# Layer norms of a Flamingo-style stack: centring on TensorE, squares on ScalarE, one scaling for each batch

## What was changed

TensorE turns a tile by a matmul with a constant matrix, the identity less 1/128, in place of the transpose, so that the tile arrives centred. ScalarE squares each centred tile from PSUM with a running sum along the features, with epsilon in its bias, and writes the variance of the tile's tokens; its squared output goes to XN, where the scaling overwrites it. VectorE's statistics (`bn_stats`, `bn_aggr`, one `tensor_scalar`) fall away, and its scalings, one per tile, become one `tensor_tensor` over all tiles of a lane. TensorE waits for all tiles of a lane before it turns them back. The constant is made on VectorE at the start; the tanh of the gates moves behind the first squares. Filler counts are unchanged.

```diff
+        centre_sb = sb("centre_sb", [P, P])
+        norm_eps = sb("norm_eps", [P, 2])
 ...
             def pe_norm_in(pe, name, j, src, warm=None):
                 for t in range(norm_tiles(name)):
-                    last = nc.tensor.transpose(norm_bank(name, j, 3)[:, t * P:(t + 1) * P], src[:, t * P:(t + 1) * P], ident)
+                    last = nc.tensor.matmul(norm_bank(name, j, 3)[:, t * P:(t + 1) * P], src[:, t * P:(t + 1) * P],
+                                            centre_sb[:, :], start=True, stop=True)
 ...
             def pe_norm_out(pe, name, j):
-                if in_attention(name, j):
-                    pe.wait_ge(norm_xn, norm_tile(name, j, NT - 1))
+                pe.wait_ge(norm_xn, norm_tile(name, j, norm_tiles(name) - 1))
                 for t in range(norm_tiles(name)):
-                    pe.wait_ge(norm_xn, norm_tile(name, j, t))
                     last = nc.tensor.transpose(norm_bank(name, j, 2)[:, t * P:(t + 1) * P], XN[j][:, t, :], ident)
 ...
-            def dve_norm_stats(dve, ch, name, j):
...
+            def act_norm_squares(act, name, j):
+                twice = name == "l2_lat"
+                act.wait_ge(norm_in, norm(name, j))
+                for t in range(norm_tiles(name)):
+                    last = nc.scalar.activation(XN[j][:, t, :], norm_bank(name, j, 3)[:, t * P:(t + 1) * P], ACT.Square,
+                                                bias=norm_eps[:, 1:2] if twice else norm_eps[:, 0:1],
+                                                scale=((1.0 + EPS if twice else 1.0) / P) ** 0.5,
+                                                accum_out=var[j][:, t:t + 1])
+                last.then_inc(norm_var, 1)
 ...
             def dve_norm_scale(dve, name, j):
+                n = norm_tiles(name)
                 dve.wait_ge(norm_rstd, norm(name, j))
-                for t in range(norm_tiles(name)):
-                    nc.vector.tensor_scalar(XN[j][:, t, :], norm_bank(name, j, 3)[:, t * P:(t + 1) * P],
-                                            mv[j][:, t, 0:1], rstd[j][:, t:t + 1],
-                                            ALU.subtract, ALU.mult).then_inc(norm_xn, 1)
+                nc.vector.tensor_tensor(XN[j][:, 0:n, :],
+                                        norm_bank(name, j, 3)[:, 0:n * P].rearrange("p (t f) -> p t f", f=P),
+                                        rstd[j][:, 0:n].unsqueeze(2).to_broadcast([P, n, P]), ALU.mult)\
+                    .then_inc(norm_xn, n)
 ...
+            def act_norm(act, name, buf, g=None, b=None):
+                for j in lanes_of(name):
+                    act_norm_squares(act, name, j)
+                act_norm_out(act, name, buf, g, b)
 ...
             def l1_attn_act(act):
                 for j in range(J):
+                    act_norm_squares(act, "l1_in", j)
+                for j in range(J):
                     act.wait_ge(l1_prod, l1_p("kv", j))
                     nc.scalar.activation(k_feat[j], bank(j, 0)[:, 0:S2], ACT.Copy).then_inc(l1_act, 1)
...
         @block.vector
         def _(dve):
+            dve.wait_ge(ident_in, 16)
+            nc.vector.tensor_scalar(centre_sb[:, :], ident, 1.0 / P, None, ALU.subtract).then_inc(setup_consts, 1)
```

More of the change, by code:

```diff
@@ L184, in flamingo_kernel @@
         ctxT = [sb(f"ctxT{j}", [P, S2]) for j in range(J)]
-        stats = [sb(f"stats{j}", [P, NT, 6]) for j in range(J)]
-        mv = [sb(f"mv{j}", [P, NT, 2]) for j in range(J)]
         var = [sb(f"var{j}", [P, NT]) for j in range(J)]
         minus_half = sb("minus_half", [P, NT])
+        centre_sb = sb("centre_sb", [P, P])
+        norm_eps = sb("norm_eps", [P, 2])
         rstd = [sb(f"rstd{j}", [P, NT]) for j in range(J)]
@@ L216, in flamingo_kernel @@
         setup_act = sem("setup_act")
-        setup_pool = sem("setup_pool")
+        setup_consts = sem("setup_consts")
         setup_most = sem("setup_most")
@@ L335, in pe_norm_out @@
             def pe_norm_out(pe, name, j):
-                if in_attention(name, j):
-                    pe.wait_ge(norm_xn, norm_tile(name, j, NT - 1))
+                pe.wait_ge(norm_xn, norm_tile(name, j, norm_tiles(name) - 1))
                 for t in range(norm_tiles(name)):
-                    pe.wait_ge(norm_xn, norm_tile(name, j, t))
                     last = nc.tensor.transpose(norm_bank(name, j, 2)[:, t * P:(t + 1) * P], XN[j][:, t, :], ident)
                 last.then_inc(norm_out, 1)
-            def dve_norm_stats(dve, ch, name, j):
-                n = norm_tiles(name)
[L345 to L359, removed]
@@ L361, in dve_norm_scale @@
-            def dve_norm_scale(dve, name, j):
-                dve.wait_ge(norm_rstd, norm(name, j))
-                for t in range(norm_tiles(name)):
-                    nc.vector.tensor_scalar(XN[j][:, t, :], norm_bank(name, j, 3)[:, t * P:(t + 1) * P],
-                                            mv[j][:, t, 0:1], rstd[j][:, t:t + 1],
-                                            ALU.subtract, ALU.mult).then_inc(norm_xn, 1)
-            def dve_norm(dve, ch, name):
-                for j in lanes_of(name):
-                    dve_norm_stats(dve, ch, name, j)
+            def act_norm_squares(act, name, j):
[7 more added lines that the diff above has]
+                last.then_inc(norm_var, 1)
@@ L371, in dve_norm, with dve_norm_scale @@
+            def dve_norm_scale(dve, name, j):
+                n = norm_tiles(name)
+                dve.wait_ge(norm_rstd, norm(name, j))
+                nc.vector.tensor_tensor(XN[j][:, 0:n, :],
+                                        norm_bank(name, j, 3)[:, 0:n * P].rearrange("p (t f) -> p t f", f=P),
+                                        rstd[j][:, 0:n].unsqueeze(2).to_broadcast([P, n, P]), ALU.mult)\
+                    .then_inc(norm_xn, n)
+            def dve_norm(dve, name):
                 for j in lanes_of(name):
@@ L379, in pool_norm, with act_norm_out @@
                         .then_inc(norm_rstd, 1)
-            def act_norm(act, name, buf, g=None, b=None, lanes=None):
+            def act_norm(act, name, buf, g=None, b=None):
+                for j in lanes_of(name):
+                    act_norm_squares(act, name, j)
+                act_norm_out(act, name, buf, g, b)
+            def act_norm_out(act, name, buf, g=None, b=None, lanes=None):
                 for j in lanes or lanes_of(name):
@@ L680, in l0_attn_act @@
             def l0_attn_act(act):
-                act_norm(act, "l0_in", FA)
+                for j in range(J):
+                    act_norm_squares(act, "l0_in", j)
+                if r == 0:
+                    act.wait_ge(loaded, 16 * len(FIRST_LOADS))
+                    nc.scalar.activation(tg_sb[:, :], gates_sb[:, :], ACT.Tanh).then_inc(setup_act, 1)
+                act_norm_out(act, "l0_in", FA)
                 for j in range(J):
@@ L705, in l0_attn_dve @@
             def l0_attn_dve(dve, ch):
-                for j in range(J):
-                    dve_norm_stats(dve, ch, "l0_in", j)
                 if r == 0:
@@ L721, in l0_attn_dve @@
                                                    ALU.add, ALU.add).then_inc(l0_dve, 1)
-                dve_norm(dve, ch, "l0_1")
+                dve_norm(dve, "l0_1")
                 def keys_values(j):
@@ L737, in l0_attn_dve @@
                                                    ALU.add, ALU.add).then_inc(l0_dve, 1)
-                dve_norm(dve, ch, "l0_2")
+                dve_norm(dve, "l0_2")
                 for j in range(J):
@@ L742, in l0_attn_dve @@
                                                    ALU.add, ALU.add).then_inc(l0_dve, 1)
-                dve_norm(dve, ch, "l0_3")
+                dve_norm(dve, "l0_3")
                 for j in range(J):
@@ L968, in l0_moe_dve @@
             def l0_moe_dve(dve, ch):
-                dve_norm(dve, ch, "l0_moe")
+                dve_norm(dve, "l0_moe")
                 dve.wait_ge(l0m_prod, l0m_p("gate", J - 1))
@@ L1085, in l1_attn_act @@
                 for j in range(J):
+                    act_norm_squares(act, "l1_in", j)
+                for j in range(J):
                     act.wait_ge(l1_prod, l1_p("kv", j))
                     nc.scalar.activation(k_feat[j], bank(j, 0)[:, 0:S2], ACT.Copy).then_inc(l1_act, 1)
-                act_norm(act, "l1_in", FA, lanes=(0,))
-                att_act(act, "l1", 1.0 / float(P) ** 0.5, lambda: act_norm(act, "l1_in", FA, lanes=(1,)),
-                        {9: lambda: l1_heads_act(act, OWN)} if LAST else {})
+                act_norm_out(act, "l1_in", FA, lanes=(0,))
+                att_act(act, "l1", 1.0 / float(P) ** 0.5, lambda: act_norm_out(act, "l1_in", FA, lanes=(1,)),
+                        {9: lambda: l1_heads_act(act, OWN),
+                         12: lambda: act_norm_squares(act, "l1_moe", OWN)} if LAST else {})
                 if LAST:
                     l1_heads_act(act, OTHER)
-                    act_norm(act, "l1_moe", FA, lanes=(OWN,))
```

(45 more changed lines are left out.)

## What the kernel has to compute

```python
def _layernorm(x, axis=-1, eps=1e-05):
    m = jnp.mean(x, axis=axis, keepdims=True)
    v = jnp.var(x, axis=axis, keepdims=True)
    return (x - m) / jnp.sqrt(v + eps)

x = x + jnp.tanh(g_xattn[0]) * _L0_xattn_ref(_layernorm(x, axis=-1), ctx_1024, ...)
x = x + jnp.tanh(g_ffn[0]) * _L0_ffn_ref(_layernorm(x, axis=-1), ...)
...
```

## Baseline

| | before |
|---|---|
| time, median of 3 runs | 769.28 us |
| profiled execution, own time | 767.71 us |
| its span, slowest core (core 6) | 765.9 us |
| TensorE busy | 652.2 us (85%) |
| VectorE busy | 416.0 us (54%) |
| ScalarE busy | 249.5 us (33%) |
| GpSimd busy | 164.1 us (21%) |
| chain that ended last | TensorE 61%, VectorE 22%, issue 6%, GpSimd 5%, ScalarE 4% |
| granted TensorE clock, cores | 0.942 to 0.951 of full speed |

### One profiled run, no edit

How to read it: one execution, slowest core, us unless ns; L and a number is a source line. 1 busy time by engine, 2 the same in 40 slices (tenths; PEclk the granted TensorE clock), 3 DMA queues, 4 the chain that set the end, 5 groups by cost and what they waited for, 6 DMA issues and landing times.

```text
span 765.9 us, 7234 instructions; the slowest of 8 cores (756.6 to 765.9 us)
## 1 busy us (share of the span) xinstructions
PE 652.2 (85%) x2551; PEld 316.1 (41%) x2565; DVE 416.0 (54%) x1068; ACT 249.5 (33%) x405; POOL 164.1 (21%) x169
## 2 busy tenths in 40 slices
PE   5869969996879869969996968998999978999765
PEld 3444423354545444523354534443442243343433
DVE  3863782468946863682468960533522464443642
ACT  1243142213531353152213532433546521221412
POOL 1141231012432141231012440000038810000010
PEclk9999998999979999999999986999879999999988
DMA  8993000000002000000000000000000000000000
GB/s 198 283 276 76 0 1 0 1 1 1 0 1 49 1 0 1 1 0 0 0 1 1 1 0 1 0 0 1 0 1 0 2 1 0 0 1 0 0 1 7
DMA packets 18644, 17.41 MB, mean 23 GB/s; under 512 B 8563, under 2 KB 15376, under 8 KB 18480
## 3 DMA queue, kind: packets, MB, share of 16 engines
q1 hardware_dynamic: 18608, 16.95, 8.4%
HBM read 16.82 MB, written 0.13 MB: 22 GB/s over the span
## 4 chain that ended last, share of the span: by engine, by line
PE 61%; DVE 22%; issue 6%; POOL 5%; ACT 4%; DMA 1%; SPq 1%; POOLq 0%; DVEq 0%; ACTq 0%
PE psum L1205 4%; PE psum L934 4%; PE psum L1220 4%; PE psum L905 4%; PE psum L321 3%; PE psum L340 3%; DVE arena L577 3%; PE psum L521 3%; PE psum L906 3%; PE psum L1848 3%; PE psum L1849 3%; PE psum L1856 3%; DVE arena L589 3%; PE psum L507 3%; DVE arena L578 2%
## 5 line engine op out<-in xcount | busy, mean ns | idle before, releaser
L378 POOL TENSOR_TENSOR rstd<-var,minus_half 128x4 f32<-128x4 f32 (+1 forms) x41 | 37.3, 909 | 383.5 <-DVE var L358 363.3
L603 POOL TENSOR_TENSOR arena<-arena 128x616 f32<-128x616 f32 x48 | 58.1, 1215 | 96.5 <-DVE arena L592 96.5
L507 PE MATMUL psum<-consts_sb,arena 128*128 128x128 f32 x240 | 37.9, 291 | 28.9 <-POOL arena L603 25.4
L321 PE MATMUL psum<-picks_sb 128*128 128x512 bf16 x211 | 57.3, 421 | 1.0 <-issue 0.4
L547 ACT ACTIVATE arena<-arena 128x616 f32<-128x616 f32 x48 | 34.4, 717 | 64.1 <-DVE arena L578 64.1
L364 DVE TENSOR_SCALAR XN<-psum,mv,rstd 128x128 f32<-128x128 f32 x138 | 46.7, 402 | 4.5 <-POOL rstd L378 4.2
L1726 POOL TENSOR_TENSOR arena<-arena 128x512 f32<-128x512 f32 (+1 forms) x32 | 39.6, 1273 | 34.3 <-ACT arena L1633 34.3
L507 PEld LDWEIGHTS psum<-consts_sb,arena 128*128 128x128 f32 x240 | 27.4, 146 | 46.4 <-POOL arena L603 42.6
L347 DVE BATCH_NORM_STATS2 stats<-psum 128x6 f32<-128x128 f32 x138 | 31.2, 285 | 21.7 <-PE psum L328 21.3
L577 DVE TENSOR_REDUCE arena<-psum 128x8 f32<-128x616 f32 x48 | 37.0, 772 | 10.4 <-PE psum L497 7.3
L497 PE MATMUL psum<-arena,FA 128*128 128x308 f32 x128 | 42.6, 421 | 0.0
(11 more groups left out here) (367 smaller groups left out, 1152.3 us busy)
## 6 DMA issues: line engine op xcount, KB each, us to landing
l2w_sb<-in_w_dram SPq DMA_DIRECT2D x2, 1408.0 KB
blocks_sb<-in_blocks_dram SPq DMA_DIRECT2D x1, 2048.0 KB
l1w_sb<-in_W_dram SPq DMA_DIRECT2D x1, 2048.0 KB
we_sb<-in_We_dram SPq DMA_DIRECT2D x3, 512.0 KB, 8.2
XT<-in_x_dram SPq DMA_DIRECT2D x4, 256.0 KB, 4.1
l2w_sb<-in_w_dram SPq DMA_DIRECT2D x2, 512.0 KB
blocks_sb<-in_blocks_dram SPq DMA_DIRECT2D x1, 960.0 KB, 8.0
FC<-in_attn_mask_dram SPq DMA_DIRECT2D x4, 154.0 KB, 4.0
```

What stands on the lines that cost most here:

```text
L321: nc.tensor.matmul(dst, picks_sb[:, 0:P].bitcast(BF16), picks_sb[:, 0:T].bitcast(BF16), start=True, stop=True)
L507: last = nc.tensor.transpose(turned_chunks()[:, c * P:(c + 1) * P], weights[u % RING][:, c * P:(c + 1) * P], ident)
L603: nc.gpsimd.tensor_tensor(w, w, row_inv[u % RING].unsqueeze(2).to_broadcast([P, HU, S2]), ALU.mult)\
```

## Measured

The edit cost 1.7% of the run time.

The changed kernel takes 783.68 us (median of 4 runs); its ratio to the kernel before is 1.0171, 95% interval 1.0102 to 1.0239, so it is slower, by about 13 us on 769.28.

What follows compares the result with a forecast made beforehand. The prediction took the kernel, where changed, as bound by one layer norm's latency. Eleven open norms (8.3 us) and eight half-token norms (1.2), with about 1 back, made 8.5 us slower: 777.5 us, range 764 to 788.

Steps and rivals of the forecast that it cites:

- a norm is bound by the latency of its chain: Where the change acts, one layer norm's latency limits, not any engine's throughput; the next stage's matmul waits for its end.
- the fillers end before XN is ready: After norm_in, the filler matmuls end before XN is ready, so they are not the limit.
- summing squares takes 0.45 us a tile: ScalarE's squares: 0.26 us to the accumulator read plus 0.19 for it; 1.8 a lane, 3.6 for two lanes.
- centring costs 0.4 us more a lane: TensorE's first turn: a lane's four plain float32 matmuls take about 1.06 us instead of 0.66.
- eleven open norms: Norms of two full lanes lying open, both rounds: each about 0.75 us later, 8.3 us in all.
- all open norms are alike: The 0.75 us drawn for one norm of two full lanes was applied to all eleven open ones, 8.3 us.
- nothing else moves: The sum has terms for norms only: 8.3 and 1.2 us lost, about 1 us given back.
- norms of half the tokens come out even: Eight norms of half the tokens come out even within 0.15 us each, entered in the sum as 1.2 us.
- about 1 us comes back in level 1's attention: Norms inside the level 1 attention give about 1 us back, since VectorE is freed there.
- The strongest way to the other side: If the accumulator read hides under the next square: 0.26 us a tile, eleven norms save about 0.6 each, 763 us.
- a sum of 8.5 us: Whole kernel: 8.3 us for eleven open norms, 1.2 for eight half-token norms, about 1 back; 777.5 us forecast.

## Afterwards

### Why the prediction came near the time for the wrong reason

The main cause of the slowdown is the order of ScalarE's program: three norms, one of them run in both rounds, had their squares queued in ScalarE's program behind activations that wait for matmuls issued after the centring. With only those squares moved ahead, the kernel took 757.93 us, 1.6% faster than before (ratio 0.9842), where the changed kernel is 1.7% slower (1.0171). With the same waits put on VectorE's statistics in the kernel before, it became 2.2% slower (1.0219).

- *That a norm is bound by the latency of its chain, and that the fillers end before XN is ready:* right about the chain. TensorE's idle time before the turn back went from 3.0 to 22.1 us, and the time followed. But 3.0 us in the whole kernel before means that the fillers hid nearly all of the wait there.
- *That summing squares takes 0.45 us a tile, 3.6 for two lanes:* too much. The forecast set the pause of one single instruction (0.26 to the read, 0.19 for it) end to end. In a row of eight, the next square starts 0.09 us after the read does: 0.34 a tile, 2.89 for eight (69.77 to 72.66).
- *That centring costs 0.4 us more a lane:* right. The first square starts 1.20 us after the turn of the tiles does, where statistics had started after 0.72. With the transpose in its place, and the centring left out, the stretch with that norm takes 8.0 us instead of 8.5, and by the spans of four cores about 6 us come back in the whole kernel.
- *That each of eleven open norms (those with no other work beside them) therefore loses 0.75 us, 8.3 in all:* this is the step that failed. The second norm of level 0 lost 0.13 us, and the last two of level 0 together gained 0.3 to 1.1 in round 1 (22.5 to 23.4 before, by core, and 22.2 to 22.3 after). With the squares of three norms moved ahead, the same operations make a kernel 1.6% faster than before, so by themselves they are no loss.
- *That all open norms are alike:* wrong, and it hid the cause. The sum had no term for queueing in ScalarE's program: the forecast drew the chain of one norm in which ScalarE has nothing else to do, and moved that sum to the others. It looked at what the new operations cost, and not at what stands ahead of them in the program of the engine that they move to. Level 0's first norm lost 3.5 and 4.7 us, level 1's experts 6.3, the first norm of level 3 4.1. The diff showed it: for the first norm of level 1 it puts the squares ahead of the key activations, for level 0's it does not.
- *That nothing else moves:* TensorE's standstill of 3.69 us lowered its granted clock (0.65 over the next full 4 us window, where it had been 1.00), and the attention behind took 32.2 us instead of 30.9. With only level 0's squares moved, it took 30.9 again. Two of eight cores of the kernel before took 32.5 and 32.8 there without such a wait, so this wait is one way to a lower clock and not the only one.
- *That norms of half the tokens come out even:* right in level 2, which took 166.1 us after and 166.2 before on core 0. The first norm of level 3, where context copies stood ahead of the squares, lost 4.1.
- *That about 1 us comes back in level 1's attention:* probably too little. In round 1 the stretch from level 0's experts to the first norm of round 2 fell from 150.7 to 148.1 us on core 0, but one core of the kernel before took 147.1. How that splits between VectorE's freed time and the clock was not tested.
- *The strongest way to the other side, 763 us if the read hides under the next square:* the read does hide in part (0.34 us a tile, where 0.26 was needed and 0.45 forecast), but the kernel got faster only when the order was mended as well.

So a sum of 8.5 us met a measured 13 us by chance: an overcharge of the operations stood in for about 21 us of queueing and of clock behind it, less some 10 that other stretches gave back.

### What to carry to other kernels

When work moves to another engine, first list what stands ahead of it in that engine's program and what each of those instructions waits for; a ready operand does not help behind an instruction that waits for work its producer issues later. Check every place where the helper is called, not one: the same helper was even or better where ScalarE was free and cost 3.5 to 6.3 us where it was not. The trace shows it as a long idle time before an instruction that is not the moved one, with the moved one following without a gap.

### What the runs showed of the hardware

A square of 128x128 from PSUM with a running sum shows two records, the ACTIVATE of 0.36 to 0.40 us and a read of the accumulator of 0.19 to 0.24, which overlap: one tile each 0.34 us in a row. The Trainium skill ("ScalarE: Activation LUTs", What ACT_TABLE_LOAD costs) gives 280 ns + 0.833 ns an element with a bias by pointer, less 93 ns in a row; that is an estimate of 0.29 us for 128 elements. The trace, which has the read as well, shows 0.34.

A wait of 3.69 us on TensorE was followed by the lower of its two clock levels (1.2 GHz) for part of the stretch behind it: 0.65 on average in the changed kernel, where the same attention without that wait had 1.00 over the windows shown. The Trainium skill ("TensorE: Matmul & The Clock Gate", What's actually happening) says that the throttled state is the default and activity releases it; the rows agree in that the clock fell after the idle time. The price here was 1.3 us on 30.9.
